# Looking up 25 small fields of the first tile with TensorE, and turning the second tile behind the first tile's last chunk

## What was changed

In the first tile alone, all 25 fields of 1,000 or 1,250 rows are looked up with TensorE, in eight batches of one to four fields, and 14 are gathered. Every batch has a PSUM bank of its own; the masks of the high part (for tables of ten rows a column group, too) are made as before, one batch after the other. The two further blocks of tables and the indices of the 25 fields are loaded ahead of the other constants; by their shapes, indices spread to 128 partitions included, this is about 2.9 MB more than before. The fields stand in a new order, with the small ones first, and the weights are ordered to match on the host. From the second tile on, 35 fields are gathered and four looked up as before. The second tile's copying and turning, which stood between the products of the first tile's chunks 2 and 3 (counted from 0), stand behind chunk 3. The dense input's split parts have a buffer of their own, and their sixteen transfers are issued at chunk 6. TensorE waits for three of the loads only where it uses them.

```diff
-LOOKED = (21, 23, 25, 27)
-LOOKS, LOOK_STEP = len(LOOKED), 2
-LOW = 8
-HIGH = 1000 // LOW
-GATHERS = [f for f in range(FIELDS) if f not in LOOKED]
-GATHERED = len(GATHERS) * 16
+ROWS_1000 = (21, 23, 25, 27, 0, 6, 7, 8, 12, 17, 30, 37)
+ROWS_1250 = (1, 11, 14, 15, 18, 20, 26, 28, 29, 33, 35, 36, 38)
+ORDER = ROWS_1000 + ROWS_1250 + tuple(f for f in range(FIELDS) if f not in ROWS_1000 + ROWS_1250)
+SMALL = len(ROWS_1000) + len(ROWS_1250)
+LOOKS = 4
+HIGH = 125
+LOW, LOW_1250 = 8, 10
+TENTH, TENTH_SHIFT = 6554, 16
+
+FIRST_LOOKS = ((0, 4, LOW), (4, 4, LOW), (8, 4, LOW), (12, 3, LOW_1250), (15, 3, LOW_1250), (18, 3, LOW_1250),
+               (21, 3, LOW_1250), (24, 1, LOW_1250))
+FIRST = len(FIRST_LOOKS)
+GATHERED, GATHERED_FIRST = (FIELDS - LOOKS) * 16, (FIELDS - SMALL) * 16
 DISTANCE_AT, HOT_AT = 1, 5
 LOOK_AT, CHOOSE_AT = 1, 5
+DENSE_AT = 6
+FIRST_READS = ((0, 0), (TILE_CHUNKS, 1))
...
-    if in_first_tile(k, start):
-        return {g: g for g in range(QUARTERS)} if at == 3 else {}
-    if at == 2 and not (last and k >= TILE_CHUNKS):
+    if at == 2 and not in_first_tile(k, start) and not (last and k >= TILE_CHUNKS):
         return {g: g - TURNS_AT for g in range(TURNS_AT, GROUPS)}
     return {}
 
@@ -102,8 +109,9 @@
 def taken(k, g, start, last):
 
 
-    quarter = GROUPS * (k % TILE_CHUNKS - 2) + g + (-3 if in_first_tile(k, start) else 1)
-    return quarter if 0 <= quarter < QUARTERS and not (last and k >= TILE_CHUNKS) else None
+    quarter = GROUPS * (k % TILE_CHUNKS - 2) + g + 1
+    here = not in_first_tile(k, start) and not (last and k >= TILE_CHUNKS)
+    return quarter if 0 <= quarter < QUARTERS and here else None
...
-            load_wide(0, 0)
+            def load_first(i):
+
+                field, count, _ = FIRST_LOOKS[i]
+                sp.dma_start(first_wide[i][:, :count * TILE],
+                             first_ids[:, field * TILE:(field + count) * TILE].to_broadcast([P, count * TILE])
+                             ).then_inc(first_loaded[i], 16)
+
+            load_first(0)
             sp.dma_start(high_sb[:, :], high_const).then_inc(look_loaded, 16)
             sp.dma_start(low_sb[:, :], low_const).then_inc(look_loaded, 16)
-            sp.dma_start(looked_sb[:, :, :], looked_tables).then_inc(look_loaded, 16)
-            load_wide(1, 1)
+            sp.dma_start(looked_sb[:, :, :], looked_tables).then_inc(table_loaded[0], 16)
+            load_first(1)
+            load_first(2)
+            sp.dma_start(more_raw, more_tables).then_inc(table_loaded[1], 16)
+            load_first(3)
+            load_first(4)
+            sp.dma_start(last_raw, last_tables).then_inc(table_loaded[2], 16)
+            for i in range(5, FIRST):
+                load_first(i)
...
+            def spread_dense():
+
+                sp.wait_ge(dense_split, 4)
...
+                    if start and k == DENSE_AT:
+                        spread_dense()
...
-                for f in GATHERS:
+                for f in range(SMALL if tile == 0 else LOOKS, FIELDS):
...
+            def first_distance(i):
+
+                _, count, low = FIRST_LOOKS[i]
+                act.wait_ge(first_loaded[i], 16)
+                at_least(act, high_done, i)
+                nc.scalar.activation(distance[:, :count * TILE], first_wide[i][:, :count * TILE], ACT.Abs,
+                                     bias=high_sb[:, low // LOW_1250:low // LOW_1250 + 1]).then_inc(distance_done, 1)
...
-                    if before:
+                    if before and not (first and k == TILE_CHUNKS):
                         store_x1(c - 1, k1)
                     for g in range(GROUPS):
+                        if first and (k, g) in FIRST_READS:
+                            read_rows(k // TILE_CHUNKS)
...
+                    if k == TILE_CHUNKS - 1 and first:
+
+                        store_x1(c, k)
+                        repeat_rows(0, 0, 1, 0)
+                        for quarter in range(1, QUARTERS):
+                            repeat_rows(0, 0, 1, quarter)
+                            store_cols(0, 1, quarter - 1, turn_ps)
+                        store_cols(0, 1, QUARTERS - 1, turn_ps)
+                        write_rows(1)
...
+            for i in range(FIRST):
+                first_distance(i)
 
             act.wait_ge(dense_loaded, 32)
             nc.scalar.copy(dense_parts[:, 0, :], dense_raw).then_inc(dense_split, 1)
+
+            for quarter in range(QUARTERS):
+                repeat_rows(0, 0, 0, quarter)
+            for quarter in range(QUARTERS):
+                store_cols(0, 0, quarter, first_turn_ps[quarter])
             act.wait_ge(dense_split, 2)
             nc.scalar.copy(dense_parts[:, 1, :], dense_rest).then_inc(dense_split, 1)
-
-            for quarter in range(QUARTERS):
-                repeat_rows(0, 0, 0, quarter)
-
             write_rows(0)
...
+            def choose(n, field, count, low, look, low_mask, emb_tile):
+
+                dve.wait_ge(look_sum, n + 1)
+
+                at_least(dve, looked_done, n)
+                shape, size = [P, count, low, DIM], count * low * DIM
                 nc.vector.tensor_tensor(
-                    chosen[:, :, :, :], look_ps.rearrange("p f (x d) -> p f x d", d=DIM),
-                    low_hot[:, bass.ds(tile, 1)].rearrange("p o f x -> p (o f) x").unsqueeze(3).to_broadcast(shape), ALU.mult,
-                ).then_inc(chosen_done, 1)
-                dve.wait_ge(chosen_done, tile + 1)
-
-                at_least(dve, rows_done, QUARTERS * tile)
-                by_field = emb[:, b, t, :].rearrange("p (m d) -> p m d", d=DIM)
-                nc.vector.tensor_reduce(by_field[:, LOOKED[0]:LOOKED[-1] + 1:LOOK_STEP],
-                                        chosen[:, :, :, :].rearrange("p f x d -> p f d x"),
+                    chosen[:, :size].rearrange("p (f x d) -> p f x d", x=low, d=DIM),
+                    look[:, :size].rearrange("p (f x d) -> p f x d", x=low, d=DIM),
+                    low_mask.unsqueeze(3).to_broadcast(shape), ALU.mult).then_inc(chosen_done, 1)
+                dve.wait_ge(chosen_done, n + 1)
+                nc.vector.tensor_reduce(emb_tile.rearrange("p (m d) -> p m d", d=DIM)[:, field:field + count],
+                                        chosen[:, :size].rearrange("p (f x d) -> p f d x", x=low, d=DIM),
...
+            def first_choose(i):
+
+                field, count, low = FIRST_LOOKS[i]
+                low_mask = (low_hot[:, 0] if i == 0 else more_hot[:, field - LOOKS:field - LOOKS + count] if low == LOW
+                            else last_hot[:, field - LOOKS - more:field - LOOKS - more + count])
+                choose(i, field, count, low, first_look_ps[i], low_mask, emb[:, 0, 0, :])
+
+            for i, (_, count, low) in enumerate(FIRST_LOOKS):
+                make_high(i, count, low)
+                if i:
+                    first_choose(i - 1)
+            first_choose(FIRST - 1)
...
+            for i, (field, count, low) in enumerate(FIRST_LOOKS):
+                table, first_field, source = ((resident, 0, 0) if field < LOOKS else (more_raw, LOOKS, 1) if low == LOW
+                                              else (last_raw, len(ROWS_1000), 2))
+                size = low * DIM
+                pe.wait_ge(table_loaded[source], 16)
+                look(i, count, size, table[:, (field - first_field) * size:(field - first_field + count) * size],
+                     first_look_ps[i])
             pe.wait_ge(const_loaded, 32)
-            pe.wait_ge(chosen_done, 1)
             for quarter in range(QUARTERS):
                 turn(0, quarter, first_turn_ps[quarter])
             pe.wait_ge(w0_ready, 1)
             pe.wait_ge(ones_ready, 1)
-            pe.wait_ge(w1_loaded, 16)
-            pe.wait_ge(top_loaded, 5 * 16)
-            pe.wait_ge(dense_ready, 2 * 16 * len(DENSE_PAIRS))
...
+                    if in_first_tile(k, first) and k == TILE_CHUNKS - 1:
+                        for quarter in range(QUARTERS):
+                            turn_next(s, k, quarter)
```

More of the change, by code:

```diff
@@ L115, in rotated, with tower @@
     return [2]
-def tower(nc, dense_t, ids, looked_ids, tables, looked_tables, turned_rows, pair_w, w1, w_top1a, w_top1b, b_top1, w_top2, b_top2, w_top3,
+def tower(nc, dense_t, ids, looked_ids, first_ids, tables, looked_tables, more_tables, last_tables, turned_rows, pair_w, w1, w_top1a, w_top1b, b_top1, w_top2, b_top2, w_top3,
           ident_const, mask_const, high_const, low_const, out):
@@ L142, in tower @@
         looked_sb = sb("looked_sb", [HIGH, LOOKS, LOW * DIM])
-        high_sb = sb("high_sb", [P, 1])
-        low_sb = sb("low_sb", [P, LOW], I32)
+        high_sb = sb("high_sb", [P, 2])
+        low_sb = sb("low_sb", [P, LOW_1250], I32)
+        first_low = sb("first_low", [P, SMALL - LOOKS], I32)
+        tens = sb("tens", [P, 2, len(ROWS_1250)], I32)
+        more_hot = sb("more_hot", [P, len(ROWS_1000) - LOOKS, LOW])
+        last_hot = sb("last_hot", [P, len(ROWS_1250), LOW_1250])
```

(87 more changed lines are left out.)

62 lines of the change are left out of this document (31 added, 31 removed).

## The program it belongs to

```python
e = jnp.stack([tbl_0[ids[:, 0]], ..., tbl_38[ids[:, 38]]], axis=1)   # [2048, 39, 16]
# _cin(e, [W0, W1]), with W0 [39*39, 128] and W1 [39*128, 128]:
X0 = Xi = e
for W in weights:
    mi = Xi.shape[1]
    z = jnp.einsum('bmd,bnd->bdmn', X0, Xi)
    z = z.reshape(z.shape[0], z.shape[1], M0 * mi)
    Xi = jnp.einsum('bdp,po->bod', z, W)
    res.append(Xi)
z = jnp.sum(jnp.concatenate(res, axis=1), axis=-1)                   # [2048, 256]
h = jnp.concatenate([z, dense_ctx], axis=1)
h = jnp.maximum(h @ W_top1 + b_top1, 0.0)
h = jnp.maximum(h @ W_top2 + b_top2, 0.0)
y = h @ W_top3
```

## Where the time went without the edit

| | |
|---|---|
| median of 3 runs | 877.5 us (876.58 to 880.39) |
| profiled execution | 877.61 us, its span 875.7 us |
| mean granted TensorE clock | 0.963 |
| TensorE busy | 770.8 us (88%) |
| VectorE, ScalarE busy | 348.2 us (40%), 304.9 us (35%) |
| GpSimd busy | 558.7 us (64%), 560 gathers |
| chain that ended last | TensorE 74%, GpSimd 16%, issue 7% |

### One profiled run, no edit

One profiled execution on the slowest core, in us unless ns is written; L12 is line 12 of the kernel. 1 busy time (PEld: TensorE's weight loads), 2 busy tenths in 40 slices (PEclk: granted clock), 3 DMA queues, 4 the chain that ended last, 5 costly groups with the idle time before them and its releaser, 6 DMA issues.

```text
span 875.7 us, 17540 instructions
## 1 busy us (share of the span) xinstructions
PE 770.8 (88%) x6560; PEld 733.4 (84%) x6560; DVE 348.2 (40%) x502; ACT 304.9 (35%) x491; POOL 558.7 (64%) x564
## 2 busy tenths in 40 slices
PE   0018588999998999989998999989998999999998
PEld 0018577998997999989997999979997999999987
DVE  2106233454543444434543444444543444454420
ACT  2022333333432444333433434333433434342322
POOL 6777777777777777777777777777777773000000
PEclk9988698999998999989998999999998999999999
DMA  8245444547463555537373546537463554343300
GB/s 256 48 36 127 74 103 111 91 106 107 104 104 78 82 121 88 115 75 107 100 103 90 75 120 97 111 78 104 102 99 96 75 118 96 100 92 86 92 2 1
DMA packets 125407, 82.51 MB, mean 94 GB/s; under 512 B 85675, under 2 KB 94899, under 8 KB 125173
## 3 DMA queue, kind: packets, MB, share of 16 engines
q1 hardware_dynamic: 41348, 66.39, 25.5%
q10 hardware_dynamic: 66048, 10.23, 11.8%
q0 software_dynamic: 17920, 4.62, 9.3%
HBM read 19.15 MB, written 5.12 MB: 28 GB/s over the span
## 4 chain that ended last, share of the span: by engine, by line
PE 74%; POOL 16%; issue 7%; ACT 1%; DMA 1%; DVE 0%; ACTq 0%; DVEq 0%
PE cin_ps L623 39%; POOL emb L339 16%; PE cin_ps L650 15%; PE mom_ps L638 8%; PE turn_bank L664 3%; PE turn_bank L673 3%; PE turn_bank L601 3%; PE turn_bank L609 2%; PE turn_bank L680 1%; PE mom_ps L761 0%; PE turn_bank L665 0%; DMA ids_sb<-in_ids 0%; ACT rows L364 0%; DMA emb<-in_tbl,ids_sb 0%; ACT x_sb L394 0%
## 5 line engine op out<-in xcount | busy, mean ns | idle before, releaser
L339 POOL DMA_INDIRECT emb<-in_tbl,ids_sb x560 | 558.5, 997 | 173.8 <-issue 170.3
L623 PE MATMUL cin_ps<-w_sb,pairs 117*128 117x128 f32 (+1 forms) x3584 | 474.1, 281 | 31.9 <-issue 14.2
L623 PEld LDWEIGHTS cin_ps<-w_sb,pairs 117*128 117x128 f32 (+1 forms) x3584 | 441.6, 196 | 41.1 <-issue 32.3
L530 DVE TENSOR_TENSOR pairs<-cols,slots 117x512 f32<-117x512 f32 (+1 forms) x256 | 176.9, 691 | 337.3 <-PE cin_ps L623 259.5
L650 PE MATMUL cin_ps<-moments,w_sb 128*128 128x128 f32 x1248 | 194.2, 279 | 0.0
L530 DVE TENSOR_TENSOR pairs<-slots 117x512 f32<-117x512 f32 x192 | 133.5, 696 | 135.1 <-PE cin_ps L623 129.2
L650 PEld LDWEIGHTS cin_ps<-moments,w_sb 128*128 128x128 f32 x1248 | 164.6, 192 | 7.9 <-issue 7.9
L400 ACT COPY moments<-mom_ps 128x640 f32<-128x640 f32 x128 | 82.3, 695 | 196.6 <-PE mom_ps L638 191.8
L638 PE MATMUL mom_ps<-diag,x_sb 64*128 64x160 f32 x1024 | 88.0, 312 | 5.4 <-ACT x_sb L394 5.4
L601 PE MATMUL turn_bank<-ident_sb,rows 128*117 128x128 f32 x244 | 39.5, 287 | 53.7 <-ACT rows L364 50.7
L638 PEld LDWEIGHTS mom_ps<-diag,x_sb 64*128 64x128 f32 x1024 | 72.4, 189 | 13.4 <-ACT x_sb L394 4.9
(11 more groups left out here) (49 smaller groups left out, 159.2 us busy)
## 6 DMA issues: line engine op xcount, KB each, us to landing
slots<-cols SPq DMA_DIRECT2D x704, 78.0 KB
emb<-in_tbl,ids_sb POOLq DMA_INDIRECT x560
turned_rows<-rows ACTq DMA_DIRECT2D x16, 312.0 KB
x0t<-turned_rows ACTq DMA_DIRECT2D x16, 312.0 KB
wide_ids<-in_looked_ids SPq DMA_DIRECT2D x16, 256.0 KB, 3.7
w_sb<-in_w SPq DMA_DIRECT2D x1, 2496.0 KB, 16.3
moments<-in_pair_w SPq DMA_DIRECT2D x1, 819.0 KB
top1a_sb<-in_w_top1a SPq DMA_DIRECT2D x1, 512.0 KB, 15.4
```

What stands on the lines that cost most here:

```text
L339: pool.indirect_dma_start(out=emb[:, s % 2, t, f * DIM:(f + 1) * DIM], out_offset=None, in_=tables[f], in_offset=bass.IndirectOffsetOnAxis ...
L530: nc.vector.tensor_tensor(pairs[:r, nk % PAIR_BUFS, :], slot[a][:r], slot[b][:r], ALU.mult).then_inc(pairs_done, 1)
L623: last = mm(cin1_ps[k % 2][:, j * OUT:(j + 1) * OUT], pairs[:r, (GROUPS * k + g) % PAIR_BUFS, j * P:(j + 1) * P], w0_sb[:r, g, :], start=( ...
```

## Expected

Bound by gathering for the first four tiles, then by TensorE. Of 26 us cut from GpSimd, 2 to 3 go to exposed turning; TensorE's path (96 + 74 = 170 us) wins about 23.5: 854 us, range 848 to 863.

## On the chip

Change in run time: -2.2%.

The changed kernel takes 857.49 us (856.58 to 858.35, 4 runs) against 877.04 us of the kernel before, run beside it; the ratio is 0.9775, with a 95% interval of 0.9752 to 0.9798. It is 19.5 us faster. The forecast was 854 us, 848 to 863. The profiled execution took 856.58 us.

A forecast was written before the change was run, and what follows sets the result against it.

The forecast's parts named there:

- bound by gathering for its first tiles: Kernel before, first four tiles: GpSimd's gathers set the pace until 193.53 us, then TensorE; only what ends sooner than that counts.
- The ceiling given: GpSimd, first tile: 21 fewer gathers at 1.25 us each, 26 us, the most the change can give.
- GpSimd done at about 167: Fourth tile's end: GpSimd reaches it 26 us sooner, at about 167 us.
- The first tile's start: First tile's first products on TensorE: near 45 to 47 us instead of 68.31, 15 us after the first copy of rows.
- the lookups, estimated at 20 us: First tile: eight batches at an estimated 2.5 us each, from about 9 us to near 30 us, later than the 14 gathers.
- the 2.9 MB of extra loads as a danger: Strongest way to end slower: lookups and loads delay the first tile to 69 us or beyond, about 885 us; slower 0.02.
- The exposed turning: Second tile, behind chunk four: copy, turning and storing about 6 us, first slot transfer about 7 us, all exposed.
- The first tile's four chunks: First tile's products: paced by 44 slot transfers issued over 35.70 us, ending near 83 us.
- the second tile's start: Second tile's products: start near 96 us, against 119.52 before.
- From there to the fourth tile's copy 74 us: Second tile's start to fourth tile's copy: 74 us as before, nearly TensorE's own pace, so the copy comes at 170 us.
- GpSimd's path did not decide: Fourth tile's copy: TensorE's path at 170 us is slightly later than GpSimd's 167, so TensorE's decides; about 23.5 us won.
- the tail did shift as a block: After the fourth tile's copy: every later tile is unchanged, so the tail was expected to shift as a block.

## Afterwards

### Why the prediction was right in direction and size, with several of its steps off

**The main cause is GpSimd's 21 gathers.** The prediction said that the kernel before is bound by gathering for its first tiles, and that only this counts. That held. With 21 gathers into a spare buffer put behind the first tile's 14, and all else of the change kept, the kernel took 876.87 us, as before the change (877.5), though its first products started 10.8 us sooner than there. The ceiling given, 21 x 1.25 = 26 us, held too: with two blocks of tables padded to 128 rows, so that they landed sooner, ScalarE waited for gathers again (4.07, 6.74 and 5.46 us), and 26.1 us were won in the trace. There the fourth tile's rows were copied at 166.24 us, where the prediction had GpSimd done at about 167. Before the change the fifth tile's copy also waited for gathers, 4.48 us, but that wait was not on the chain that ended last.

**The first tile's start was put at 45 to 47 us and came at 55.95 us.** The step that failed is that the lookups, estimated at 20 us, would run from about 9 to about 30 us. The batches cost what was said: one began about every 2.6 us once the tables were there (28.08, 30.67, 33.22). But TensorE waited 4.4 us for the second block of tables and 7.9 us for the third, and the lookups ended at 40.5 us. This line of the chain of waits of the changed kernel has the third block, 1015.6 KB, from issue to landing:

```profile
6.00 22.04 DMA moments<-in_last_tables
```

The prediction named the 2.9 MB of extra loads as a danger and gave them no time in the sum. The table was not alone: when the batches did not wait for it, the first products came only 1.8 us sooner, since ScalarE then waited 7.75 us for indices that were loaded behind it.

Sharing with the loads behind it is the smaller part: with these held back the block was used 4.5 us sooner, while the DMA engines were busy 0.38 to 0.48 of the time. The larger part is the shape of the loads, 125 partitions. With both blocks padded with zeros to 128 and nothing else changed, the first batch on the third block ran at 16.73 us and not at 28.08, the first products came at 45.57 us, as forecast, and the kernel took 850.16 us. The Trainium skill, "DMA: Bandwidth & Descriptors", section "Why a DMA increments its semaphore by 16 and not by 1", says that a transfer is split over the largest number of engines, up to 16, that divides the slowest dimension of both sides; by that rule, as an estimate from it, 125 rows go over 5 engines and 128 over 16. The traces agree: 5 of 16 is 0.31, and down to 0.38 were busy with the gathers beside it when the other loads were held back; and from 10 to 14 us, with no load held back, the share was 0.54 with 125 rows and 1.04 with 128, though by then SyncE had also issued more of the loads behind. No trace here counts the engines of one load.

**The exposed turning was put at 13 us and took 18.0 us** (89.40 to 107.36): ScalarE's copies and stores took 8.1 us up to the first slot's issue at 97.47, and 9.9 us more passed to the first product. The first tile's four chunks, put at 37 us as the pace of their 44 slot transfers, took 33.5 us (55.95 to 89.40), a little in the other direction: TensorE paced them, busy 32.9 of the 33.5 us, and the last of those transfers was issued by 81.98 us. Together with the late start this puts the second tile's start at 107.36 us, where 96 was forecast. Placing the turning there is a cost of the change: with the turning put back between chunks 2 and 3, and all lookups kept, the kernel took 850.91 us.

**From there to the fourth tile's copy 74 us were taken as nearly TensorE's own pace; it was 65.9 us** (107.36 to 173.28). This step failed too. The 74 us of the kernel before still held waits for gathers, 10.88 and 8.12 us on ScalarE; without them the leg is 8.1 us shorter. With 21 gathers put back the waits were 10.54 and 9.46 us, and the leg was 74.6 us again (119.35 to 193.98). They had been counted as work, though the prediction itself said that the chain of waits ran through GpSimd there.

**The sum came out near by luck, because the misses cancelled.** The second tile's start was 11.4 us late, and the leg after it 8.1 us short; the fourth tile's copy came at 173.28 us, not 170, and of the 23.5 us forecast the median gave 19.5 (20.9 in the span). GpSimd's path did not decide, as said: no copy of rows waited for a gather. But the path was not TensorE's alone. TensorE was busy 64.5 of the 65.9 us of that leg, and the chain that ended last ran through SyncE's issues of transfers from 97.47 to 159.14 us. After that copy the lead over the kernel before hardly changed: 18.8 us at chunk 15 of the 64 (counted from 0) and 20.9 at the end. The difference came between chunks 15 and 31, where the granted clock was 0.98 and in the kernel before 0.97. So the tail did shift as a block.

### What to carry to other kernels

Where an engine that runs ahead of the others is the limit for the first part of a kernel, cutting its work is worth up to what it cuts, as far as the other engines keep up: here 26 us were cut and 19.5 came out. Starting the first piece sooner was worth nothing without it; the same work put back in a spare buffer shows which of the two it was. A stretch taken from the old trace as "the next engine's own pace" has to be cleared of the waits that the change removes. Check how many partitions a load on the path to the first result fills: three rows of padding were worth 7.3 us here, holding back the loads behind them about 2.5.

### What the runs showed of the hardware that was not expected

- A load of 1015.6 KB to 125 partitions took 22.04 us from issue to landing beside others, and 17.6 us at most with the loads behind it held back (issued at 5.92, used at 23.57), with the DMA engines at 135 to 137 GB/s. Padded to 128 partitions it was in use at 16.73 us with no load held back, and from 10 to 14 us the engines moved 378 GB/s, where they had moved 147 with 125.
- SyncE took 11.4 us to issue 16 transfers (133.68 to 145.04), 0.7 us each on average. A set that isn't urgent holds up an urgent one behind it: the third tile's slots were issued 5.0 us after their columns were complete. Alone this cost less than the scatter of the runs; with the start 4 us sooner, by the loads held back, it was what took the lead over the kernel before from 21.8 to 17.7 us. With the turning put back between chunks 2 and 3 the trace shows the same: the slots were issued 7.6 us after their columns were complete, and the lead fell from 26.7 to 21.3 us.
